# Moving the split of rows from the updates into the opening turn of the walks

### Which function is being tuned?

```python
def _pool_max(h, edge_src, edge_dst):
    return segment_max(h[edge_src], edge_dst)          # 0 where a node has no edge
h1 = relu(x @ Wp1.T + bp1);  p1 = _pool_max(h1)
x  = relu(concat([x, p1]) @ Wm1.T + bm1);   p2 = _pool_max(x)
y2 = relu(concat([x, p2]) @ Wm2.T + bm2);   x = layernorm(y2 + x)
p3 = _pool_max(x)
y3 = relu(concat([x, p3]) @ Wm3.T + bm3);   x = layernorm(y3 + x)
# both expert stages: logits = z @ gate (+ bias); top_k(logits, 2)
```

### Which lines change?

1. `update` no longer splits rows. Walks 2 and 3 now split them: their first turn gathers all 26 steps, and the ten DVE pieces follow its steps 0 to 3 and 5 to 10. This turn, which came after the groups, now comes ahead of them.
2. The last group of the walks is written out after the loop, and in the very last turn nothing is prepared for a turn after it (comparisons, diagonals, spreads, the staging of indices).
3. The rows of the first runs' ends (`run`) are gathered once all but the last 13 steps are stored; a row that lies in the last 13 steps is selected from the state in SBUF by masks (`late_at`, `late_row`).
4. The scores are taken, and their maxima and indices found, by group (`Scores.take`) in the stage that makes them; two banks in turn hold them, and the updates' products use two banks in place of three.
5. Update 1 stores its last group tile by tile.

```diff
 THREE_PICKS = ((8, 17, 25), (0, 1, 6))
+SPLIT_AT = (0, 1, 2, 3, 5, 6, 7, 8, 9, 10)
@@ setup, run_rows
+vec.tensor_scalar(c.late_at[:, :], step_no[:, LANE - RING:LANE], f[:, 1:2], None, ALU.is_equal)
+step(vec.tensor_scalar(f[:, 4:5], f[:, 1:2], float(LANE - RING), None, ALU.is_lt))
...
@@ class RowPicks
+        self.skip = skip
...
+        if self.skip:
+            return
         for s in range(self.K):
             self.diagonal(vec, s, s)
...
-    def beside(self, vec, i, n):
+    def beside(self, vec, i, n, last):
+        opening = isinstance(i, int) and i < 0
         for s, at in enumerate(self.steps):
-            if n == (at + 3) % TURN:
-                self.compare(vec, i * self.K + (s + (self.K if at + 3 < TURN else 0)), s)
-            if n == at - 4:
+            next_turn = at + 3 < TURN
+            if n == (at + 3) % TURN and not (last and next_turn) and not (opening and not next_turn):
+                self.compare(vec, i * self.K + (s + (self.K if next_turn else 0)), s)
+            if n == at - 4 and not last:
                 self.diagonal(vec, i * self.K + (s + self.K), s)
@@ class SplitRows
+    def piece(self, vec, n):
+        if n in SPLIT_AT:
+            part, g = list(self.in_order())[SPLIT_AT.index(n)]
+            part(vec, g)
@@ edge_walk
+    plain = 1 if len(work) == 1 else 0
...
+            if plain:
+                gather_turn(0, range(TURN))
+            with pool.Fori(plain, TURNS) as i:
+                gather_turn(i, gathered)
+            if reduce != "sum":
+                for q in range(len(PARTS)):
+                    pool.wait_ge(stored[q], 16 + 16 * (TURNS * 2 - 1))
+                pool.indirect_dma_start(run[:, :], None, dram["state"][:, :],
+                                        bass.IndirectOffsetOnAxis(c.run_idx[:, 0:1], 0)).then_inc(run_in, 16)
             for q in range(len(PARTS)):
                 pool.wait_ge(stored[q], 16 + 16 * TURNS * 2)
...
             else:
-                pool.indirect_dma_start(run[:, :], None, dram["state"][:, :],
-                                        bass.IndirectOffsetOnAxis(c.run_idx[:, 0:1], 0)).then_inc(run_in, 16)
                 pool.wait_ge(merged, 1)
...
+            def late_row(j):
+                vec.wait_ge(walked, LANE - RING + (j + 1 + CREDIT))
+                if j == 0:
+                    vec.tensor_scalar(late[:, :], state[:, 0, :], c.late_at[:, 0:1], None, ALU.mult
+                                      ).then_inc(late_step, 1)
+                else:
+                    vec.wait_ge(late_step, j)
+                    vec.scalar_tensor_tensor(out=late[:, :], in0=state[:, j, :], scalar=c.late_at[:, j:j + 1],
+                                             in1=late[:, :], op0=ALU.mult, op1=ALU.add).then_inc(late_step, 1)
...
                         piece(n)
-                    vec.wait_ge(walked, i * TURN + ((h + 1) * RING + CREDIT))
...
+                        if last and h == 1 and j > 0 and reduce != "sum":
+                            late_row(j - 1)
+                    if not last:
+                        vec.wait_ge(walked, i * TURN + ((h + 1) * RING + CREDIT))
+                        stage(i + 1, h)
+                        vec.wait_ge(idx_ready, i * 2 + (h + 3))
...
+            def between(i, w):
+                def piece(n):
+                    w.between(vec, n)
+                    if plain:
+                        split.piece(vec, n)
+                walk_turn(i, piece, range(TURN) if plain else gathered)
...
             if reduce != "sum":
+                late_row(RING - 1)
+                vec.wait_ge(late_step, RING)
                 vec.wait_ge(run_in, 16)
+                vec.tensor_tensor(run[:, :], run[:, :], late[:, :], ALU.add).then_inc(late_step, 1)
@@
-UPDATE_BANKS = (2, 3, 7)
+UPDATE_BANKS = (2, 3)
+SCORE_BANKS = (6, 7)
@@ class Scores
+    def take(self, vec, g):
+        r, tiles = self.r, rows_of(g)
+        step = Chain(vec, self.top_step, 2 * g)
...
+        for t in tiles_of(g):
+            last = vec.max(r.top[:, t, :], r.logits[:, t, :])
+        step(last)
+        for t in tiles_of(g):
+            last = vec.max_index(r.top_i[:, t, :], r.top[:, t, :], r.logits[:, t, :])
+        step(last)
@@ class Mixed1, class Own
+    LAST_DIFFERS = True
@@ update
+                else:
+                    for t in tiles_of(g):
+                        sp.wait_ge(done, t + 1)
+                        sp.dma_start(tile_rows(out_rows, t), layer.rows[:, t, :]).then_inc(saved, 16)
...
-                    if parts is not None:
-                        if j == (4 if ln else 3) and within(k - HIGH_AFTER):
-                            act.wait_ge(done, k if ln else k * J + J)
-                            split.high(act, k - HIGH_AFTER)
-                        if j == (2 if ln else 1) and within(k - MID_AFTER):
-                            split.mid(act, k - MID_AFTER)
...
-                if parts is not None and ln and within(k - 2):
-                    split.rest(vec, k - 2)
-                if parts is not None and not ln and within(k - 1):
-                    split.low(vec, k - 1)
-                if parts is not None and not ln and within(k):
-                    split.rest(vec, k)
-                if parts is not None and ln and within(k - 2):
-                    split.low(vec, k - 2)
+                if last and within(k - 4):
+                    scores.take(vec, k - 4)
+                    scores.take(vec, k - 4)
```

More of the change, by code:

```diff
@@ L605, with __init__ @@
 class RowPicks:
-    def __init__(self, c, sb, name, parts, steps, picked_banks, spread):
+    def __init__(self, c, sb, name, parts, steps, picked_banks, spread, skip):
         self.c, self.parts, self.steps, self.picked_banks, self.spread_to = c, parts, steps, picked_banks, spread
+        self.skip = skip
         self.K = len(steps)
@@ L669, in open, with pick @@
             self.spread_src(pe, s, s)
-    def pick(self, pe, i, s, walked, credit, first=0, end=NT):
+    def pick(self, pe, i, s, walked, credit, last_turn=False, first=0, end=NT):
         if first == 0:
             pe.wait_ge(self.hot_ready, i * self.K + (s + 1))
-            pe.wait_ge(walked, i * TURN + max(1, self.steps[s] + 1 + credit - TURN))
+            pe.wait_ge(walked, i * TURN + (self.skip * TURN + max(1, self.steps[s] + 1 + credit - TURN)))
         for t in range(first, end):
@@ L718, in all_scalar, with in_order, all_vector @@
                 self.mid(act, g - 1)
-    def all_vector(self, vec):
+    def in_order(self):
         for g in range(G + 1):
             if g < G:
-                self.rest(vec, g)
+                yield self.rest, g
             if g > 0:
-                self.low(vec, g - 1)
+                yield self.low, g - 1
+    def all_vector(self, vec):
+        for part, g in self.in_order():
+            part(vec, g)
         vec.wait_ge(self.low_ready, G)
+    def piece(self, vec, n):
+        if n in SPLIT_AT:
+            part, g = list(self.in_order())[SPLIT_AT.index(n)]
+            part(vec, g)
     def low(self, vec, g):
@@ L731, in low, with edge_walk @@
                           ).then_inc(self.low_ready, 1)
-def edge_walk(c, name, table, reduce, work=None, parts=None, pattern=None, split_rows=None):
+def edge_walk(c, name, table, reduce, work, parts=None, pattern=None, split_rows=None, split_left=None):
     nc, dram = c.nc, c.dram
-    work = work or (Work(), Work(), Work())
     assert sum(w.TURNS for w in work) == SLOTS
+    plain = 1 if len(work) == 1 else 0
     restart = c.cut if reduce == "max" else c.keep
@@ L758, in edge_walk @@
         carry = sb("carry", [P, D])
-        run = sb("run", [P, D])
+        if reduce != "sum":
+            run = sb("run", [P, D])
+            late = sb("late", [P, D])
+            late_step = c.sem(f"{name}_late_step")
         walked, idx_ready, turn_go = c.sems(name, "walked", "idx_ready", "turn_go")
@@ L769, in edge_walk @@
             steps, banks = pattern
-            picks = RowPicks(c, sb, name, parts, steps, [c.bank[b][:, 0:D] for b in banks], c.bank[7][:, 0:P])
+            picks = RowPicks(c, sb, name, parts, steps, [c.bank[b][:, 0:D] for b in banks], c.bank[7][:, 0:P],
+                             plain)
         split = None
         if split_rows is not None:
+            scratch = state if split_left is None else split_left
             split = SplitRows(c, name, split_rows, parts,
-                              state[:, 0:2 * J, :].rearrange("p (a j) d -> p a j d", a=2))
+                              scratch[:, 0:2 * J, :].rearrange("p (a j) d -> p a j d", a=2))
         gathered = [n for n in range(TURN) if not picks or picks.slot(n) is None]
@@ L779, in arrivals, with is_last @@
             per_turn = sum(m % RING == n % RING for m in gathered)
-            return i * (16 * per_turn) + 16 * sum(m % RING == n % RING and m <= n for m in gathered)
+            if plain and isinstance(i, int) and i == 0:
+                return 16 * (n // RING + 1)
```

(95 more changed lines are left out.)

48 lines of the change are left out of this document (27 added, 21 removed).

### Where does the old version spend its time?

One profiled execution on the slowest core, in us unless ns is written; L12 is line 12 of the kernel. 1 busy time (PEld: TensorE's weight loads), 2 busy tenths in 40 slices (PEclk: granted clock), 3 DMA queues, 4 the chain that ended last, 5 costly groups with the idle time before them and its releaser, 6 DMA issues. The chain is left out here.

```text
span 3032.6 us, 49702 instructions
## 1 busy us (share of the span) xinstructions
PE 2239.2 (74%) x14804; PEld 1788.6 (59%) x14805; DVE 1919.9 (63%) x3992; ACT 539.1 (18%) x1381; POOL 1867.8 (62%) x1927
## 2 busy tenths in 40 slices
PE   5547777556996557477675999999659999977484
PEld 3224455346995334355454888888448888866374
DVE  4546666453123666666664887887688878857534
ACT  3002111132233631011113000000320000005121
POOL 1777777633552057777774777777447777762374
PEclk8776888757998678788887999999879999987687
DMA  6676666635535256666664666666346666652246
GB/s 213 215 227 219 213 216 214 195 89 159 161 117 170 103 185 230 221 224 218 216 217 133 205 223 218 222 219 219 114 136 229 219 218 215 216 183 71 87 130 203
DMA packets 261538, 567.19 MB, mean 187 GB/s; under 512 B 55902, under 2 KB 122246, under 8 KB 261446
## 3 DMA queue, kind: packets, MB, share of 16 engines
q0 software_dynamic: 91248, 249.03, 29.3%
q1 hardware_dynamic: 166918, 313.81, 28.4%
q10 hardware_dynamic: 3280, 3.28, 0.3%
HBM read 301.79 MB, written 264.15 MB: 187 GB/s over the span
## 5 line engine op out<-in xcount | busy, mean ns | idle before, releaser
L855 DVE SCALAR_TENSOR_TENSOR walk_state<-walk_state,walk_mark,walk_ring 128x256 f32<-128x256 f32 x1552 | 750.6, 484 | 411.0 <-DMA walk_ring<-support,walk_idx 157.0
L679 PE MATMUL bank<-graph_parts,walk_pick_hot 128*128 128x256 bf16 x8400 | 960.3, 275 | 10.9 <-DVE walk_pick_hot L656 10.9
L679 PEld LDWEIGHTS bank<-graph_parts,walk_pick_hot 128*128 128x128 bf16 x8400 | 823.9, 99 | 131.7 <-DVE walk_pick_hot L656 11.3
L817 POOL DMA_INDIRECT walk_ring<-a,walk_idx x736 | 716.7, 974 | 286.8 <-issue 151.4
L817 POOL DMA_INDIRECT walk_ring<-h,walk_idx x400 | 393.1, 983 | 245.1 <-DVE walk_state L867 118.3
L817 POOL DMA_INDIRECT walk_ring<-support,walk_idx x416 | 406.7, 978 | 187.6 <-issue 93.8
L656 DVE TENSOR_TENSOR walk_pick_hot<-bank,walk_node 128x3200 bf16<-128x3200 f32 x116 | 404.0, 3483 | 2.7 <-PE bank L664 2.7
L2028 DVE TENSOR_TENSOR experts_result<-bank,experts_down_b 128x256 f32<-128x256 f32 x120 | 50.9, 424 | 287.3 <-PE bank L1975 287.3
L1955 PE MATMUL bank<-experts_cols,experts_up_w 128*128 128x128 f32 x1472 | 192.7, 283 | 25.9 <-SPq L1915 15.3
L1955 PEld LDWEIGHTS bank<-experts_cols,experts_up_w 128*128 128x128 f32 x1472 | 181.7, 199 | 28.7 <-issue 25.7
L1975 PE MATMUL bank<-experts_down_w,experts_hidden 128*128 128x256 f32 x736 | 182.8, 386 | 0.0
(11 more groups left out here) (436 smaller groups left out, 2861.8 us busy)
## 6 DMA issues: line engine op xcount, KB each, us to landing
state<-walk_state SPq DMA_DIRECT2D x256, 512.0 KB
state<-walk_state SPq DMA_DIRECT2D x128, 384.0 KB
state<-walk_state SPq DMA_DIRECT2D x128, 256.0 KB
walk_mix_cols<-z_cols SPq DMA_DIRECT2D x20, 640.0 KB
walk_ring<-a,walk_idx POOLq DMA_INDIRECT x736, 3.3
experts_up_w<-in_L_ffn_w SPq DMA_DIRECT2D x18, 512.0 KB, 8.4
experts_down_w<-in_L_ffn_w SPq DMA_DIRECT2D x18, 512.0 KB, 5.2
walk_ring<-support,walk_idx POOLq DMA_INDIRECT x416, 2.9
```

The source lines that it names most:

```text
L679: last = pe.matmul(self.picked_bank(s), self.hot[:, s, t, :], self.parts[:, t, part, :], start=(t == 0 and part == 0), stop=(t == NT - 1 a ...
L817: pool.indirect_dma_start(ring[:, j, :], None, table[:, :], bass.IndirectOffsetOnAxis(idx[:, h, j:j + 1], 0)).then_inc(arrived[j], 16)
L855: vec.scalar_tensor_tensor(out=state[:, j, :], in0=state[:, (j - 1) % RING, :], scalar=mark[:, h, j:j + 1], in1=row, op0=join, op1=merge). ...
```

### How fast was the old version?

| what | before |
|---|---|
| time, median of 3 | 3035.01 us |
| the profiled execution: its own time, span of its profile | 3034.3 us, 3032.6 us |
| DVE busy | 1919.9 us, 63% |
| PE matmul busy | 2239.2 us, 74% |
| ACT busy | 539.1 us, 18% |
| POOL (GpSimd) busy | 1867.8 us, 62% |
| moved by DMA | 567.19 MB, mean 187 GB/s over the span |
| mean granted TensorE clock | 0.849 of full speed |

### Did it help?

New time over old: 0.9923, so faster.

The changed kernel takes 3012.85 us (median of 4, 3004.88 to 3014.68) against 3034.85 us (median of 4, 3030.08 to 3039.14): ratio 0.9923, 95% interval 0.99 to 0.9946, 22 us less where 37 were forecast. The profiled execution took 3014.68 us, with a span of 3012.5 us.

What follows compares the result with a forecast made beforehand. Each stage ends in a barrier, so shortening a stage shortens the kernel unless another engine or a transfer then ends it. Terms summed to 40 us, less 3 kept back, giving 2998 us, between 2983 and 3013.

Steps and rivals of the forecast that it cites:

- the 3 us held back: Subtracted from the summed gain of 40 us, for two product banks in place of three and pieces waiting on ScalarE.
- First update: Update 1 without the row split: ends with relu and one tile's store, loop additions no longer stretched; 10 us less.
- Second update: Update 2 without the row split, on nearly always busy DVE: the store of five tiles ends it; 8 us less.
- Opening turns: Walks of three picks: first step about 9 us sooner, turn grows from 29 to 35 us; net 8 us less over two.
- last turns: Ends of the two walks of three picks: two comparisons fewer, 13 small steps more; 1 us less each, 2 together.
- the strongest way to the other side: Transfers and PE hold the walks' turns, opening turn 55 us, two banks cost 5 us per saturated update: near 3045; slower 0.02.
- Ends of walks: DVE's 4.31 us wait for run rows goes, carry still turned and copied; 2 us less in each of three walks, 6.
- Ranks by group: In two routes, only one group's share of finding maxima and indices stays exposed; 3 us less each, 6 together.

### Why was the prediction right in direction and 15 us too hopeful?

The main cause of the measured outcome: the row split cost 21 us in two updates in which nothing else hid it, and the walks that took it over gave 12 of them back, because GpSimd's gathers, and not VectorE, set their pace. That leaves 8.7 us net of the 20.1 by which the spans of the two profiled executions differ; most of the rest comes from the ends of the walks (7.8) and the ranks (7.1 net). With the split alone put back into the updates, updates 1 and 2 went from 34.7 and 55.6 us to 42.8 and 68.5, and walks 2 and 3 from 485.9 and 488.3 to 479.4 and 482.5; the kernel took 3016.53 us, 14.1 less than the kernel before beside it, so the net of the moved split lies between 4 us (by the two medians, 3016.53 and 3012.85) and 9 (by the stages), and is not clear of the noise.

The total of 3012.85 us lies just inside the upper end of the forecast, 3013, and that is partly luck: the walks that took the split over came out 23.6 us worse than forecast, and the second update (4.8 us better) and the 3 us held back covered a part of it. The chance of 0.95 on faster held in the plain sense, at 0.8%.

- First update, forecast 10 us less: 7.8 less. The end is the store, as said, but relu and store leave 4.4 us behind the last addition where about 2 had been allowed, and the additions came 2.9 us sooner where 4 had been put down.
- Second update, forecast 8 us less: 12.8 less, the largest single gain. From the first addition to the last rows it is 49.4 us in place of 60.0, as VectorE was busy nearly all of that time, and from there to the next stage 5.8 in place of 8.0, which the store now ends. The mechanism was right (the split pieces were on VectorE's path, the store now ends the stage), the term was too small by 5 us.
- Opening turns and last turns of the two walks of three picks, forecast 8 and 2 us less: 13.6 us more in sum. This is the step that failed. It costed the opening turn by VectorE's work (first step, steps, comparisons, ten pieces) and named the three additional gathers without a price; its own figures, 9 us sooner and 6 longer, also make 3 us for each walk and not 4. The first steps did come 9 us sooner, but that gave almost nothing, as GpSimd began its gathers 1.1 us into the stage before and after, and behind the opening turn starts one every 1.28 us in the mean; 23 of them make 29.4 us, which is the turn of 29 us that the forecast took as given. What the opening turn costs is the time from its first gather to the first of the second turn: 31.8 and 32.4 us before, 39.9 and 38.7 after. Three more gathers are 3 x 1.28 = 3.8 us of this. Waits of GpSimd for steps that came late, 2.3 and 2.8 us before, are gone. The rest is that the pieces hold up nine or ten gathers: with one operand of each piece read from PSUM, at the same 1.48 us on VectorE, the time fell to 33.3 us in both walks, and the walks were 6.4 and 5.1 us shorter than in the changed kernel beside it. The steps of the opening turn of walk 2, first step to first step of the next turn, took 30.4 us before, 39.5 after and 35.0 with the operand in PSUM: the 35 that the forecast put down is the turn without the hold-up.
- Of that sum, the last turns were to give 2 us. With the split alone put back the two walks were together 1.3 us longer than in the kernel before. The masked steps can hold up a gather too: in the last turns of walks 2 and 3 of the changed kernel one gather beside them took 2.80 and 3.65 us in place of 0.95.
- Transfers and TensorE were the strongest way to the other side that the forecast named. Transfers do not set the pace: with under half of the states stored the walks moved 157 GB/s in place of 220 and took 484.8 and 484.7 us in place of 485.9 and 488.3. Leaving out one gather in each turn took 24 us off each walk. That way's other half, TensorE, is near: its matmuls were busy for 95% of a stretch of walk 2, and for 98% with one gather fewer.
- Ends of walks, forecast 6 us less: 7.8 less over three. The wait for the run rows at the end of walk 2 went from 4.31 us to none, and the carry kept the rest, as said. In walk 1, which has the 13 masked steps and no split in its turns, they show no cost: it took 524.3 us where it had taken 526.0, and 521.6 in another execution of the changed kernel.
- Ranks by group, forecast 6 us less: the two routes are 11.5 us shorter, but the convolution is 2.5 us longer and update 3 is 1.9 longer, 7.1 us in sum. Both additions came again in another execution of the changed kernel (61.9 and 83.0 us). The finding of maxima and indices now stands in these two stages, and the two product banks do as well; the 3 us held back may lie there, but no run took the two apart.
- Experts 0 to walk 1 took 2.3 us more in the profiled execution without any edit there; another execution of the changed kernel took 367.3 in place of 368.2, so part of it is scatter.

The Trainium skill, SBUF — State Buffer, section "Who interferes with whom", states that a VectorE instruction with two SBUF inputs contends with a GpSimd instruction that reads SBUF, and that one with at most one SBUF input, outside the modes that use both ports, does not. The trace agrees with that rule: the gather, whose indices lie in SBUF, took 1.49 us or more beside a two-input piece, and 0.95 us beside a piece with one. The same section reports an earlier probe in which a `tensor_tensor` did not stall a DMA, and infers that writing descriptors needs only the write side of the shared ports; for these gathers the measurement says otherwise, as a `tensor_tensor` with two SBUF inputs did hold them up.

### What carries over to other kernels?

Before work is moved under a loop that seems to have room, find the instruction that comes at a fixed interval in it: here the gather on GpSimd, 0.95 us and a gap of 0.30 that no row names a releaser for, 23 times in a turn of 29 us. Price the move by how many of those it adds and by whether the moved work holds them up, not by the busy time of the engine that does the work. Look also at when that instruction starts: taking work away ahead of the first step gained little here, as the gathers had begun 1.1 us into the stage all along. Work moved out of a stage whose end it sets gains all the same, so both sides have to be summed.

### What did the runs show of the hardware?

A `tensor_tensor` of 128x1280 with both inputs in SBUF made the indirect gather beside it take 1.49 to 2.23 us in place of 0.95; the same shape and time with one input in PSUM left it at 0.95, with single ones of 1.07 to 1.21. The held-up gather ended 0.81 to 0.83 us behind the end of the piece during which it began, in all nineteen cases of the changed kernel's first profile: what it loses is what is left of the piece, and not a fixed sum. The 3.48 us comparisons, with one input in PSUM, held up none of the 237 gathers that began during them (0.97 us at the most). The walk's own steps, also with two inputs in SBUF but 0.48 us long, showed little in the mean of the later gathers, 0.98 and 0.99 us; but where steps and masked steps followed each other without a gap, single gathers took 2.80 and 3.65 us. Taking 59 MB of stores away hardly changed the gathers' interval behind the first 26 (1.273 and 1.281 us against 1.281 and 1.283).
